# A two-layer decoder on one core: the cross attention joined to the attention before it, and four smaller moves

### What does this kernel compute?

```
x = x + line_attention(norm(x))           # 16 heads: exterior products of 4-vectors, normalised to unit lines,
                                          # causal softmax of their products, values, output projection
x = x + cross_attention(norm(x), ctx)     # 16 heads of 16 features: softmax(q k / 4) v over 375 positions, with biases
x = x + experts(norm(x), top 2 of 8)      # router, relu(x W1 + b1) W2 + b2 with 1024 hidden units
x = x + linear_attention(norm(x))         # 8 heads of 32: rotated q and k, (q (k^T v) + sum v) / (q sum k + n),
                                          # plus a 5-tap convolution of v, times a gate, output projection
x = x + cross_attention(norm(x), ctx)     # as above, without biases
x = x + experts(norm(x), top 1 of 8)
```

### Which lines change?

1. The cross attention becomes a class `Cross` whose steps for each engine are called from the stage ahead: `line_and_cross` and `linear_and_cross` are one block each, without a barrier between the two attentions. All eight PSUM banks are one tile `full`; `Cross` gets six of them by name (s, p, o, m, x, k). The last iterations of the first attention take in `x_turn`, `queries`, `keys` and the bias rows of blocks 0 and 1; a stretch written out by hand then mixes the last two blocks' output with the eleven first score rounds, which have no identity products any more. Constant tiles (`zeros`, ones in `kT`, zeros in `qT`) are set at the start of the first attention.
2. In the rounds, `keys(t + 2, 1)` stands behind round four (slot 3), not behind slot 5. The context values are spread over slots 3, 4 and 5. The logits move to spare columns of the bank `bm`; `keys(b, 0)` then waits for `x2_t` (ScalarE's copy of the rows), not for `lg_set`. SP issues both halves of the keys ahead of the negative maxima.
3. From round 118 of 128 (`LAST`) on, when no plain scores are left, the shifted scores use `bsc` and `bp` in turn, and a round waits for the exponential before the last one. `values(15, 3)` stands right behind round 127.
4. Seven identity products (fp32, 128 x 128) behind `located` in the routing, nine at the head of the experts' TensorE stream.
5. The linear attention's rows are normalised on VectorE (L178), not on ScalarE; the two POOL instructions go.

```
+class Cross:
+    LAST = PAIRS * NB - (PAIRS + 2)
+    def shifted_banks(self, b, pair):
+        r = self.PAIRS * b + pair
+        return self.bsc if r >= self.LAST and (r - self.LAST) % 2 == 0 else self.bp
...
             def round_of(t, slot):
...
+                if r == c.LAST:
+                    pe.wait_ge(c.maxed, PAIRS * NB)
+                    reused(pe, c.exped, r - 1)
+                else:
+                    reused(pe, c.exped, r if r < c.LAST else r - 1)
...
             def keys(b, m):
                 if m == 0:
-                    reused(pe, lg_set, b - 4)
+                    reused(pe, c.x2_t, b - 4)
...
+            u_turn(NB - 2)                      # TensorE, layer 0, behind the line attention's loop
+            values(NB - 1)
+            cs.context_values(0, 0)
+            pe.wait_ge(rooted, 2 * NB)
+            cs.first_round(0, 0)
+            ao_turn(NB - 2)
+            cs.first_round(0, 1)
+            out_product(NB - 2)
...
             last.then_inc(located, 1)
+            for _ in range(7):
+                pe.matmul(br[:, 0:P], g.ident[:, :], g.ident[:, :], start=True, stop=True)
...
+            for _ in range(9):                  # at the head of the experts' TensorE stream
+                pe.matmul(bh[0][:, 0:P], g.ident[:, :], g.ident[:, :], start=True, stop=True)
...
-                act.activation(xn[:, b % 2, :], g.x[:, b, :], ACT.Identity, scale=g.rstd[:, b:b + 1],
-                               bias=shift[:, b:b + 1]).then_inc(x_normed, 1)
+                layer_norm(dve, g, xn[:, b % 2, :], b).then_inc(x_normed, 1)
```

More of the change, by code:

```diff
@@ L1158, in _ @@
         def _(pe):
+            cs = cx.tensor_steps(pe)
             def x_turn(b):
@@ L1254, in _ @@
                     numerators(t - 1)
+            pe.wait_ge(x_t, NB)
+            cs.x_turn(0)
+            inverse_spread(NB - 2)
+            keys_values(NB - 1)
+            q_turn(NB - 1)
+            cs.queries(0)
+            pe.wait_ge(conv_based, NB)
+            pe.wait_ge(g_copied, NB)
+            cs.bias_rows()
+            out_product(NB - 2)
+            cs.keys(0, 0)
+            numerators(NB - 1)
+            cs.keys(0, 1)
+            cs.x_turn(1)
+            cs.keys(1, 0)
+            inverse_spread(NB - 1)
+            cs.queries(1)
+            cs.keys(1, 1)
+            pe.wait_ge(roped, 3 * NB)
+            pe.wait_ge(v_copied, NB)
+            cs.first_round(0, 0)
+            cs.context_values(0, 0)
+            pe.wait_ge(den_added, NB)
+            pe.wait_ge(kv_masked, NB)
+            pe.wait_ge(sums_copied, NB)
+            pe.wait_ge(q_t, NB)
+            cs.first_round(0, 1)
+            cs.context_values(0, 1)
+            cs.first_round(0, 2)
+            out_product(NB - 1)
+            cs.first_round(0, 3)
+            cs.context_values(0, 2)
+            for pair in range(4, 8):
+                cs.first_round(0, pair)
+            cs.first_round(1, 0)
+            cs.shift_turn(0)
+            cs.first_round(1, 1)
+            cs.first_round(1, 2)
+            cs.x_turn(2)
+            pe.wait_ge(cx.bo_set, 1)
+            pe.wait_ge(x_summed, NB)
+            cs.rows()
         @block.scalar
         def _(act):
+            cs = cx.scalar_steps(act)
             def weigh(b):
@@ L1444, in _ @@
                     row_stats(t - 3)
+                if t == NB - 2:
+                    cs.normed_row(0)
+            invert(NB - 1)
+            add_out(NB - 2)
+            cs.q_copy(1)
+            divide(NB - 1)
+            gate_row(NB - 1)
+            dve.memset(bnd[:, :], 0.0).then_inc(cx.bo_set, 1)
+            cs.maximum(0, 0)
+            row_stats(NB - 2)
+            cs.maximum(0, 1)
+            cs.maximum(0, 2)
+            add_out(NB - 1)
+            row_stats(NB - 1)
+            cs.normed_row(2)
+            for pair in range(3, 8):
+                cs.maximum(0, pair)
+            cs.shift_rows(0)
+            for pair in range(3):
+                cs.maximum(1, pair)
+            cs.rows()
         @block.gpsimd
         def _(pool):
+            cs = cx.gpsimd_steps(pool)
             def base(b):
```

1190 lines of the change are left out of this document (682 added, 508 removed).

### Where does the old version spend its time?

One profiled execution on the slowest core, in us unless ns is written; L12 is line 12 of the kernel. 1 busy time (PEld: TensorE's weight loads), 2 busy tenths in 40 slices (PEclk: granted clock), 3 DMA queues, 4 the chain that ended last, 5 costly groups with the idle time before them and its releaser, 6 DMA issues. The chain is left out here.

```text
span 1463.7 us, 34595 instructions
## 1 busy us (share of the span) xinstructions
PE 1290.5 (88%) x13568; PEld 1029.9 (70%) x13568; DVE 702.0 (48%) x1744; ACT 557.0 (38%) x1246; POOL 444.1 (30%) x654
## 2 busy tenths in 40 slices
PE   5998889999998299999994999789999998559996
PEld 2666467777776199999993777567777776459996
DVE  4785545555551622222222999545555552322222
ACT  2777145555553022222221555135555553112221
POOL 4985300010000256665543221200000000135662
PEclk9999799999996599999996999799999997579998
DMA  7000111111110389999974000011111110279994
GB/s 242 2 2 2 23 32 37 39 37 39 39 31 11 132 279 344 344 346 344 323 278 105 1 1 1 15 32 40 46 43 43 42 43 23 77 207 347 363 359 148
DMA packets 61355, 177.89 MB, mean 122 GB/s; under 512 B 20608, under 2 KB 41953, under 8 KB 46756
## 3 DMA queue, kind: packets, MB, share of 16 engines
q0 software_dynamic: 22176, 141.55, 27.1%
q1 hardware_dynamic: 39044, 34.46, 9.3%
HBM read 147.62 MB, written 12.85 MB: 110 GB/s over the span
## 5 line engine op out<-in xcount | busy, mean ns | idle before, releaser
L975 DVE TENSOR_REDUCE xa_mx<-xa_ps_s 112x2 f32<-112x750 f32 x246 | 231.5, 941 | 213.1 <-PE xa_ps_s L704 209.7
L892 ACT ACTIVATE xa_p<-xa_ps_p 125x672 f32<-125x672 f32 x256 | 186.9, 730 | 243.0 <-PE xa_ps_p L710 243.0
L710 PEld LDWEIGHTS xa_ps_p<-xa_qT,xa_kT 32*125 32x125 f32 x3072 | 200.6, 192 | 97.9 <-ACT xa_p L892 66.3
L710 PE MATMUL xa_ps_p<-xa_qT,xa_kT 32*125 32x112 f32 x3072 | 244.9, 292 | 26.8 <-DVE xa_mx L975 10.3
L704 PE MATMUL xa_ps_s<-xa_kT,xa_qT 32*112 32x375 f32 x984 | 220.5, 524 | 0.8 <-DMA xa_qT<-xa_qU 0.8
L1803 PEld LDWEIGHTS ex_ps_h<-ex_xT,ew_w 128*128 128x128 f32 x1792 | 212.1, 194 | 4.8 <-issue 2.0
L1803 PE MATMUL ex_ps_h<-ex_xT,ew_w 128*128 128x128 f32 x1792 | 212.6, 278 | 1.3 <-ACT ex_xT L1833 1.3
L1814 PE MATMUL ex_ps_y<-ew_w,ex_hT 128*128 128x256 f32 x896 | 203.2, 379 | 1.7 <-issue 1.3
L1814 PEld LDWEIGHTS ex_ps_y<-ew_w,ex_hT 128*128 128x128 f32 x896 | 165.7, 190 | 22.6 <-issue 1.7
L1837 ACT ACTIVATE ex_hT<-ex_ps_h,ew_w 128x128 f32<-128x128 f32 x224 | 69.9, 363 | 269.1 <-PE ex_ps_h L1803 257.6
L1849 DVE TENSOR_SCALAR ex_hT<-ex_ps_h,ew_w 128x128 f32<-128x128 f32 x224 | 68.3, 346 | 177.9 <-PE ex_ps_h L1803 174.2
(11 more groups left out here) (304 smaller groups left out, 1983.6 us busy)
## 6 DMA issues: line engine op xcount, KB each, us to landing
xa_kT<-xa_kU SPq DMA_DIRECT2D x128, 93.8 KB, 2.2
xa_qT<-xa_qU SPq DMA_DIRECT2D x64, 56.0 KB
xn<-xa_x SPq DMA_DIRECT2D x32, 112.0 KB, 2.2
lin_yg<-ys SPq DMA_DIRECT2D x16, 224.0 KB, 6.0
cT<-in_ctxT SPq DMA_DIRECT2D x4, 750.0 KB, 8.4
xa_qT<-xa_nmT SPq DMA_DIRECT2D x128, 1.8 KB
x<-in_x SPq DMA_DIRECT2D x4, 448.0 KB, 6.4
xn<-x SPq DMA_DIRECT2D x16, 112.0 KB, 2.1
```

The lines of the kernel that those rows point to most:

```text
L710: return pe.matmul(bp[0:CT, i, c * S:(c + 1) * S], kT[r:r + 32, b % RB, n, c * CT:(c + 1) * CT], qT[r:r + 32, b % RB, n, :], start=True, s ...
L892: act.activation(p[slot % 4][:, :, :], bp[0:CT, :, 0:NC3 * S], ACT.Exp).then_inc(exped, 1)
L975: dve.tensor_reduce(mx[:, b % 2, j:j + 2, n], score_banks(b, pair)[0:S, :, 0:CL], AX, ALU.max).then_inc(maxed, 1)
```

### How long did it take before?

| | us |
|---|---|
| median of 3 runs (lowest, highest) | 1477.19 (1467.15, 1481.33) |
| the profiled execution (its span) | 1465.43 (1463.7) |
| TensorE busy, of the span | 1290.5 (88%) |
| VectorE, ScalarE, GpSimd busy | 702.0, 557.0, 444.1 |
| mean granted TensorE clock | 0.921 of full speed |

### Faster or slower?

Change in run time: -4.4%.

The changed kernel takes **1403.05 us** (median of 10 runs, 1398.13 to 1405.96); the kernel before, in the same jobs, 1475.05 (10 runs, 1458.23 to 1484.66). The ratio is 0.9555, 95% interval 0.9518 to 0.9592. The forecast was 1420, range 1390 to 1450: the time lies inside, 17 us under the number. The profiled execution took 1402.02 (span 1399.8, mean granted clock 0.954) against 1465.43 (span 1463.7, 0.921).

A forecast was written before the change was run, and what follows sets the result against it. TensorE was taken as underused at seams and tails, with rounds waiting on the logits. Terms -14 - 16 - 7.5 - 20 - 3.5 + 3.5 + 0.5 = -57 took 1465.4 to 1408.4; 11.8 carried over gave 1420 us, range 1390 to 1450.

The forecast's parts named there:

- layer 0's seam: Line to cross attention, layer 0: first shifted scores at 169.6 instead of 183.41, -14 us, ends -6 and -20.
- the tails: Last ten rounds of each cross attention: bank-pair wait goes, TensorE stays filled, -20 us for both layers, ends -4 and -28.
- the 0.5 for GpSimd: Line attention: GpSimd gets two small scalings, +0.5 us, ends 0 and +2.6.
- rival 1: Seams lose the clock: score rounds at half level take 1.6 instead of 0.82 us, 13 us more, 1433; chance 0.17.
- Layer 1's seam: Linear to cross attention, layer 1: added work fits in holes, first score about 931, -16 us, ends -8 and -20.
- The rounds: Cross attention blocks: 11.0 us wait of keys on logits goes, slot 3 costs +3.6, -7.5 us, ends 0 and -11.
- Rival 4: Negative maxima land late in every block behind the second keys' DMAs, slower, 1510 at 3 us; chance 0.03.
- The experts: First group of hidden products, both layers: identity products bring the clock up, -3.5 us, ends -3.9 and +1.
- The linear attention: VectorE's iteration there grows by the 0.40 us normalisation, +3.5 us, ends -1 and +6.
- Rival 2: Tails stay slow: clock falls as before, -4 us in place of -20, 1436; chance 0.13.
- Rival 3: Joint does not overlap: seams give only barrier and part of the prologue, -6 and -8, 1436; chance 0.10.

The follow-up runs named there:

- experiment 5: The changed kernel itself run once more, nothing changed: 1401.14 us, ratio 0.9573.
- experiment 6: The changed kernel with identity products added in the waits of both seams: 1395.71 us, ratio 0.9528.
- experiment 8: The changed kernel with experiment 1, experiment 6 and experiment 7 together, plus four identity products in block 14's first slots: 1394.67 us, ratio 0.9527.
- experiment 1: The changed kernel with the linear attention's row normalisation back on ScalarE and two small operations back on GpSimd: 1400.48 us, ratio 0.953.
- experiment 2: The changed kernel with all shifted scores in one pair of PSUM banks to the end, as before: 1428.11 us, ratio 0.9717.
- experiment 7: The changed kernel with fifteen identity products, not nine, at the head of layer 0's experts: 1407.38 us, ratio 0.9607.
- experiment 9: The changed kernel with GpSimd's addition, from block 5 on, held back until VectorE's convolution of block b-5 ends: 1403.37 us, ratio 0.9551.
- experiment 3: The changed kernel with the keys' second half back in the last slot, context values and SP's order as before: 1405.27 us, ratio 0.956.

### Why was the prediction right or wrong?

*The time.* The sum against the profiled execution said 1408.4; 1402.0 was measured there, so the terms together were 6.4 us short. Part of that closeness is luck: single terms missed by +3.8 us (layer 0's seam) to -6.3 (the tails). The rest of the 17 us, about 10.7, is the carry-over: the forecast added the 11.8 by which the runs of before stood above their profiled execution, and after the change the median stands only 1.0 above its own. Why the runs of before spread over 26 us and those of after over 8 stays open: there is one trace of before. No run undoes the joint or the bank of the logits alone; what they gave is read from the rows before and after, while the tails, the normalisation and the products have a run each.

*Layer 0's seam, -14, measured -10.2.* The start was right: scores of block 15 to 144.5 (144.4 forecast, so the 0.5 for GpSimd is not to be seen), first round at 151.69 (150). From the first maximum to the negative maxima 14.6 us (152.97 to 167.54), 12.8 forecast; the rest 5.0 (6.1). The miss is the clock: **rival 1's mechanism is there**, in the first score rounds of this layer, with 0.66 in the first ten microseconds, and 0.50 in other executions of the same instructions; layer 1 has it in its last two score rounds alone. It is no fixed price but changes from run to run, first exponential at 170.5 to 179.2. With those ten microseconds at full level (experiment 5, and 6 and 8, which add products) the term is -13.9 to -14.4, the number forecast. By the rule of the Trainium skill that the forecast weighed ("TensorE: Matmul & The Clock Gate", Part 1: throttled by default, released by activity) the seam would fall; the traces agree in seven of the eight executions that hold layer 0's seam as it is (0.50 to 0.68 in the first ten microseconds), and in experiment 5 the clock stayed at 1.00 there, behind the same wait of 1.86 us.

*Layer 1's seam, -16, measured -17.3.* Right, though the first shifted scores came at 924.40, not about 948: that figure held none of the 22.8 us that earlier stages had saved. With them it is 947.2, and the first score round, forecast at 931, is at 931.2.

*The rounds, -7.5, measured -12.5, beyond the end of -11.* The mechanism was right, the size off. Slot 0 gained 0.54 per block where the wait was 0.50, in 24 blocks, and slot 3 paid 0.06, not 0.13: the step that counted the fillers of slot 3 one by one (1.33 against 1.20) took all of the difference as time. These 24 blocks give 11.6 us; the rest is block 0 of layer 0, 16.99 instead of 17.89 us, and that is chance, since it took 18.2 to 18.4 in experiments 1, 2, 5, 7 and 9. Not forecast at all was the guard against single late blocks (experiment 3). Rival 4 did not come: no round waits for the negative maxima but the first of each layer, as before.

*The tails, -20, measured -26.* The ten last rounds were forecast at 14 to 15 us in place of 24.7, and took 15.9 on the same ruler (427.43 to 443.34), so the step was nearly right in size, but its working was not: the 7.74 us taken for five rounds (443.50 to 451.24) run to the start of the fifth and hold four, and ten at that pace, without the wait, would by my estimate be 17.3. That two rounds without a filler between them take 1.23 together made up for it. The larger miss is the kernel before in layer 1: its tail was taken as that of layer 0, without a row of its own. Timeline of TensorE before, the first two of layer 1's last ten rounds:

```profile
1225.69 0.91 PE L710 MATMUL xa_ps_p<-xa_qT,xa_kT 32*125 32x112 f32 x12 [0.64 <-ACT xa_p L892]
1228.61 1.60 PE L710 MATMUL xa_ps_p<-xa_qT,xa_kT 32*125 32x112 f32 x12
```

The second was at half level already; in layer 0 the fifth was the first to slow down. So the last two slots of block 14 took 3.61 and 4.08 us (2.07 and 2.19 in layer 0), and from the seventh exponential of block 14 to the last one's end the rounds took 28.8 us, against 23.8; now they take 15.0 in both layers. Layer 0 gave back 1.5 by two slow slots of block 14 (2.50, 3.16), which experiments 1, 2, 5, 7, 8 and 9 don't have.

*The experts, -3.5, measured -2.2* (-0.5 and -1.8; the gather's +0.7 in layer 1 stands apart). Layer 1 as forecast; in layer 0 the step "if the identity products bring the clock up" failed in this execution. The products ended 1.40 us ahead of the transposes, and experiment 7, which fills that wait, has the group at 3.81; but experiment 6 has it at 3.81 with a wait of 1.35, so the wait alone does not decide.

*The linear attention, +3.5, measured +4.0* (+2.2 to +4.5 over all executions with this stage). The sum is right, its working not. The iteration was forecast at 8.4 to 8.5 us and took 8.73: 0.32 for the normalisation and 0.34 for a contention that the forecast didn't have. It is hidden in the sum because the filling of the pipeline gained: the first iteration took 6.85 us instead of 8.23, and the first rotation came about 1.5 us sooner.

*Rivals 2 and 3* did not come: the tail's clock is 1.00, and both seams begin beside the other attention's last blocks.

### What carries over to other kernels?

Read every copy of a stage in the trace before multiplying one copy's gain by two: the tails differed by 5 us between the layers. A short wait ahead of dense matmuls costs its length and the clock behind it, and whether the clock falls can change from run to run; a few products without a purpose in exactly that wait went with the full clock in both traces that had them, as did one of the eight without. An operation moved to another engine also moves what comes after it, so look at what now runs beside its neighbours on GpSimd and VectorE.

### What did the runs show of the hardware that was not expected?

Identical instructions had first exponentials 8.7 us apart in layer 0, and 7.4 of these lie between the first maximum and the negative maxima, where the granted clock differed (1.00 to 0.50 in the seam's first ten microseconds).

What looks like a far larger case of the contention of VectorE and GpSimd stands at the line attention's end; no wait of TensorE in the trace ends on it there. Timeline of VectorE and GpSimd after:

```profile
134.08 2.68 DVE L178 TENSOR_SCALAR xa_xn<-x,mv,rstd 112x256 f32<-112x256 f32 x1
...
133.55 2.63 POOL L782 MEMSET xa_kT<- 128x1500 f32 x2
```

A row normalisation that takes 0.40 us elsewhere took 2.68, and ended at 136.76, 0.58 us behind GpSimd's two fills. It is the same in all ten traces with this seam (2.68 to 2.70). No run moved the fills, so the cause is argued from the overlap.
